# Where TensorE's groups of rows and its other work stand in a block

## The chip, the cores and the metric

The kernel runs on one core of one Trainium2 chip, in one launch. The metric is device microseconds of one execution. Before the change it is 13932.96 us, the median of 3 runs (13930.92 to 13934.58).

## The reference, cut to what matters

Four graph layers, each followed by a residual sum and a layer norm, over 8 images of 2048 nodes with 128 features; `adj` is 8 x 2048 x 2048, f32.

```python
x = _layernorm(x + L0(x, adj, W, b))        # D^-1/2 (adj + I) D^-1/2 x W^T + b
# layer 1, the attention:
mask = where(adj > 0, 0, -1e22)
q, k = x @ WQ, x @ WK
h = relu(q[:, None, :, :] + k[:, :, None, :])        # 2048 x 2048 x 128 for each image
score = einsum('bijd,d->bij', h, p)
x = _layernorm(x + softmax(score + mask) @ x)
x = _layernorm(x + L2(x, adj, weight, bias))         # like L0
x = _layernorm(x + L3(x, adj, W, b))
```

Most of the work is `score`: for each of the 16384 rows i of all images, relu(q + k_i) is a tile of 128 features x 2048 nodes, and its sum weighted by p over the features is one row of scores.

## The kernel before, in words

An image is c, from FIRST (-1) to LAST (6) in the program's count, before them OPENING and after them CLOSING. Each has 16 blocks t of 128 score rows, and each block 32 groups g of four rows; a place is a number t * 32 + g. All five engines (TensorE, VectorE, ScalarE, GpSimd, and SyncE for DMAs) walk the places of the image in the same written order (`attention`, one for each engine), each with its own queue, and semaphores alone tie them. In each place an engine first does the other work that the tables put there (`side`, line 547 SyncE, 744 GpSimd, 866 ScalarE, 1018 VectorE, 1196 TensorE), then its part of the group.

A group is either a scalar group ("A": ScalarE makes all four rows with ACTIVATE, f32, line 908) or a packed group ("D": VectorE, line 1088, and GpSimd, line 688, make rows that hold a pair of f16 values in each f32 word, from a split of q and k). `makers` (line 274) says who makes which row: "DDPP" two by VectorE and two by GpSimd, "DPPP" one and three (`THIRD_ROWS`), and in `LENT_ROWS` GpSimd makes a row of a scalar group. TensorE's `score_rows` (line 1229) adds a group to four banks of PSUM, with one f32 matmul for a row and bank in a scalar group and two f16 matmuls in a packed one. The rows stand in two rings, one for each kind of group, each with RING = 2 groups: rows of a group may be written when TensorE has read the group of that kind two before (`rows_used`, lines 686, 902, 1086). `KINDS`, `GROUP_NO` and `MADE` (lines 337 to 347) count groups and rows, so that every wait follows from the tables.

The last block's softmax lies over the next block's groups. At place 1, behind its rows of group 1, VectorE reads the four banks and adds the mask (`masked_scores`, line 1031); TensorE's group 0 overwrites bank by bank and waits for each read (line 1237). ScalarE makes the exponentials at EXP_AT; TensorE turns the weights (TURN_AT), ScalarE copies them (COPY_IN, between the first and the second row of a scalar group), TensorE multiplies them with x (MULTIPLY_AT); VectorE takes the norm's inputs at NORM_AT, GpSimd the root at ATT_ROOT_AT, VectorE writes at OUTPUT_AT; the next mask is loaded at MASK_LOAD_AT and made at MASK_AT.

In the same blocks the other layers of the neighbouring images are worked off. Units: half tiles of `adj` of the image after the next are loaded, turned by TensorE at SLOTS (7 in a block, two for a unit, from block 0 to block 8 or the first place of block 9), copied by ScalarE at EVICT (`copy_unit`, 801) and summed for the degrees at SUM_UNIT (810). Steps: layer2 in blocks 2 to 5, layer3 in 6 to 9, layer0 in 10 to 13, one step of 512 nodes in a block. A step adds 16 pieces of turned `adj` (PIECES_AT, line 1149, each loaded four ahead by SyncE, line 479), itself (SELF_AT), is copied by ScalarE (TURNED_AT, 830), projected by TensorE (PROJECT_AT, 1171), summed by VectorE (SUM_AT, 972), its root taken by GpSimd (ROOT_AT, 662) and normalised by VectorE (NORM_OUT_AT, 993). GpSimd scales the inputs at SCALE_AT (705) and adds the bias at BIAS_AT (723); in block 9 it also takes the roots of the degrees (692 to 742). QK gives the places at which q and k of a layer0 step are made, split and stored.

In the first image (c = -1) blocks 0 to 8 have units and no steps; in the last (c = 6) there are no units, and steps in blocks 2 to 9 alone. `units_in(c, t)` (268) is true where a unit's first half has its slot in block t: the last unit, 31, has places 62 and 63 of 7 a block, so its first half lies in block 8.

Before, the scalar groups of a block are 2, 5, 7, 10, 13, 15, 18, 21, 23, 26, 29, 31, and where there are units 5 is packed instead.

## Time and profile before

| | us |
|---|---|
| median of 3 runs | 13932.96 |
| the profiled execution | 13921.96 |
| its span, first to last instruction | 13920.2 |
| TensorE busy | 12944.8 (93%) |
| VectorE busy | 12353.1 (89%) |
| ScalarE busy | 12465.2 (90%) |
| GpSimd busy | 11710.4 (84%) |

"Busy" is the union of an engine's instructions, without its waits. The span holds 194 us of opening before the first score group and 180 us of closing after the last. TensorE's matmuls overlap at their ends by some 0.2 us, so the time of a group is best read from its start to the next start. DMA queues are busy for 21% of the span.

### The profile page before, as it was taken

To read this page: it belongs to the slowest core of one execution; us is meant where nothing else is said; L and a number is where in the kernel's file an instruction comes from. 1 tells how busy PE (TensorE), PEld (TensorE's weight loads), DVE (VectorE), ACT (ScalarE), POOL (GpSimd) and SP (SyncE) were. 2 spreads that over 40 slices of the span, in tenths; PEclk is the share of its full clock that TensorE was granted. 3 is DMA by queue.
4 is the path that set the end of the run, shared out by engine and by line. 5 is a ranking of instruction groups with operands and counts; after the bars stand their busy time and mean duration, and the time that the engine had idled before them with its cause. 6 is when DMAs were issued, how large, how long until landed. Compare 5 with 4: busy or idle time off the path is not lost.

```text
span 13920.2 us, 320252 instructions
## 1 busy us (share of the span) xinstructions
PE 12944.8 (93%) x143877; PEld 6304.3 (45%) x143877; DVE 12353.1 (89%) x8531; ACT 12465.2 (90%) x8292; POOL 11710.4 (84%) x6447
## 2 busy tenths in 40 slices
PE   7889989999899998999989999899998999999998
PEld 3444434444444444444444444444444444444443
DVE  6998998889988899888998889988899888998995
ACT  5999998899988999889998899988998889999994
POOL 4888888888888888888888888888888888888884
PEclk9999999999999999999999999999999999999999
DMA  4111112221122212222122211222112222111103
GB/s 143 52 46 48 52 57 82 86 64 48 61 82 89 61 43 65 85 88 61 38 74 82 87 57 45 68 85 84 56 45 73 82 83 62 36 47 56 43 16 110
DMA packets 752100, 918.85 MB, mean 66 GB/s; under 512 B 62608, under 2 KB 511120, under 8 KB 748688
## 3 DMA queue, kind: packets, MB, share of 16 engines
q1 hardware_dynamic: 750736, 898.36, 21.0%
q8 instruction: 1138, 18.64, 0.6%
q14 instruction: 226, 1.85, 0.0%
HBM read 705.23 MB, written 184.55 MB: 64 GB/s over the span
## 4 chain that ended last, share of the span: by engine, by line
PE 57%; ACT 18%; DVE 17%; POOL 6%; issue 2%; DMA 1%; SPq 0%; POOLq 0%; DVEq 0%; ACTq 0%
PE score L1247 42%; ACT scalar_rows L908 16%; DVE pair_rows L1088 15%; PE acc L1163 8%; POOL pair_rows L688 5%; PE turn L1134 3%; PE acc L1224 2%; PE acc L1181 1%; DVE q_pair L1016 0%; DMA piece<-adj_turned 0%; DVE gx L997 0%; PE acc L1169 0%; ACT q_pair L808 0%; PE turn L1193 0%; ACT att_turned L884 0%
## 5 line engine op out<-in xcount | busy, mean ns | idle before, releaser
L688 POOL TENSOR_SCALAR pair_rows<-q_pair,k_pair_cols 128x2050 f32<-128x2050 f32 x5628 | 11036.4, 1980 | 1855.6 <-PE score L1247 1827.5
L1088 DVE TENSOR_SCALAR pair_rows<-q_pair,k_pair_cols 128x2050 f32<-128x2050 f32 x4864 | 11076.7, 2341 | 1287.0 <-PE score L1247 1272.6
L908 ACT ACTIVATE scalar_rows<-q_f,k_cols 128x2048 f32<-128x2048 f32 x5808 | 11159.1, 2004 | 231.9 <-PE score L1247 222.0
L1247 PE MATMUL score<-pair_rows,unit_window 128*32 128x512 f16 x83936 | 5467.1, 396 | 713.7 <-DVE pair_rows L1088 560.6
L1247 PE MATMUL score<-scalar_rows,sign_window 128*32 128x512 f32 x46464 | 5424.5, 596 | 153.4 <-ACT scalar_rows L908 152.1
L1247 PEld LDWEIGHTS score<-pair_rows,unit_window 128*32 128x32 bf16 x83936 | 2873.8, 97 | 3452.7 <-issue 1043.0
L1247 PEld LDWEIGHTS score<-scalar_rows,sign_window 128*32 128x32 f32 x46464 | 1810.9, 110 | 2981.2 <-issue 2602.2
L1163 PE MATMUL acc<-piece,q_f 128*128 128x512 f32 x2944 | 1411.8, 602 | 17.0 <-DMA piece<-adj_turned 15.3
L808 ACT ACTIVATE q_pair<-turn 128x512 f32<-128x512 f32 x448 | 262.1, 585 | 765.5 <-PE turn L1134 765.5
L1163 PEld LDWEIGHTS acc<-piece,q_f 128*128 128x128 f32 x2944 | 502.6, 190 | 529.9 <-issue 469.1
L1224 PE MATMUL acc<-x,att_turned 128*128 128x128 f32 x4096 | 560.1, 280 | 0.0
L1224 PEld LDWEIGHTS acc<-x,att_turned 128*128 128x128 f32 x4096 | 505.6, 194 | 57.3 <-issue 57.3
L884 ACT ACTIVATE att_turned<-turn 128x512 f32<-128x512 f32 x512 | 301.4, 589 | 115.5 <-PE turn L1134 115.2
L1134 PEld LDWEIGHTS turn<-ident,att 128*128 128x128 f32 x2048 | 222.8, 145 | 321.4 <-issue 316.2
L1134 PE MATMUL turn<-ident,att 128*128 128x128 f32 x2048 | 347.9, 294 | 3.8 <-ACT att L880 3.1
L1040 DVE CUSTOM_DVE_ANT_0 att<-score,att 128x512 f32<-128x512 f32 x512 | 323.1, 685 | 11.7 <-PE score L1247 11.5
L1134 PE MATMUL turn<-ident,q_pair 128*128 128x128 f32 x1920 | 296.9, 279 | 27.7 <-DMA q_pair<-in_adj_dram 20.4
L1029 DVE TENSOR_SCALAR att<-att 128x2050 f32<-128x2050 f32 x128 | 291.7, 2279 | 0.0
L1134 PEld LDWEIGHTS turn<-ident,q_pair 128*128 128x128 f32 x1920 | 219.9, 142 | 122.3 <-issue 94.8
L880 ACT ACTIVATE att<-att,row_parts 128x2048 f32<-128x2048 f32 x128 | 256.4, 2003 | 12.9 <-DVE row_parts L1044 12.9
L821 ACT ACTIVATE y_turned<-q_pair 128x1024 bf16<-128x1024 f32 x224 | 237.0, 1058 | 7.1
L818 ACT ACTIVATE y_turned<-q_pair 128x1024 bf16<-128x1024 f32 x224 | 235.1, 1049 | 0.0
(101 smaller groups left out, 2664.9 us busy)
## 6 DMA issues: line engine op xcount, KB each, us to landing
piece<-adj_turned SPq DMA_DIRECT2D x1472, 256.0 KB, 2.8
q_pair<-in_adj_dram SPq DMA_DIRECT2D x240, 512.0 KB, 4.6
adj_turned<-q_pair SPq DMA_DIRECT2D x224, 512.0 KB, 4.9
att<-in_adj_dram SPq DMA_DIRECT2D x128, 820.0 KB, 4.9
att<-in_adj_dram SPq DMA_DIRECT2D x128, 204.0 KB, 5.1
q_f<-in_adj_dram SPq DMA_DIRECT2D x16, 512.0 KB, 5.5
gx<-in_x_dram SPq DMA_DIRECT2D x32, 256.0 KB, 3.9
adj_turned<-pair_rows SPq DMA_DIRECT2D x8, 1024.0 KB, 11.3
```

Of the source, the lines that this page charges most:

```text
L688: ins = pool.tensor_scalar(slot_row(n, g, u), pairs_of(c + 1), 3.0e38, k_pair_cols[:, t % 2, QUAD * u + g:QUAD * u + g + 1], ALU.min, ALU.max)
L808: nc.scalar.activation(stage(c)[:, k * BANK:(k + 1) * BANK], turn[1][:], ACT.Copy).then_inc(turn_free[1], 1)
L880: nc.scalar.activation(att, att, ACT.Exp, bias=neg_max, accum_out=row_sum).then_inc(exp_ready, 1)
L884: nc.scalar.activation(att_turned[:, cc % 2, :], turn[0][:], ACT.Copy).then_inc(turn_free[0], 1)
L908: ins = nc.scalar.activation(slot_row(n, g, u)[:, 0:N], q_of(c + 1), ACT.Relu, bias=k_cols[:, t % 2, QUAD * u + g:QUAD * u + g + 1])
L1029: nc.vector.tensor_scalar(att_wide[:, 0:N + 2], in_parts(att_wide), 0.0, NEG_INF, ALU.is_le, ALU.mult).then_inc(mask_ready, 1)
L1040: nc.vector.tensor_tensor_reduce(out=part, in0=score[:, cc, :], in1=part, scale=1.0, scalar=-3.0e38, op0=ALU.add, op1=ALU.max, accum_out=b ...
L1088: ins = nc.vector.tensor_scalar(slot_row(n, g, u), pairs_of(c + 1), k_pair_cols[:, t % 2, QUAD * u + g:QUAD * u + g + 1], None, ALU.max)
L1134: ins = nc.tensor.transpose(turn[k][:, j * P:(j + 1) * P], src(j), ident[:])
L1163: nc.tensor.matmul(acc[1][:], scaled(c)[:, i, :], turned, start=(i == 0), stop=(i == T - 1)) \
L1224: ins = nc.tensor.matmul(acc[0][:, 0:D], att_turned[:, cc % 2, j * P:(j + 1) * P], x1[:, cc * PER + j, :], start=(cc == 0 and j == 0), sto ...
L1247: ins = nc.tensor.matmul(score[QUAD * u:QUAD * (u + 1), cc, :], (unit_window if pair else sign_window)[:, QUAD - 1 - g:2 * QUAD - 1 - g], ...
```

## The change

The tables are written anew. A block's sort is "steps" (with a step, units or not), "units" or "plain" (neither), and "roots" is for block 9 where it has units; each sort has its own scalar groups and its own `THIRD_ROWS`. Step blocks have ten scalar groups (2, 5, ..., 23, 27, 31), unit blocks 11, plain blocks 12; where a step block has units rows of scalar groups are not lent any more. TensorE's other work stands in front of groups 1, 4, 7, 10, 13, 16, 19, 22, 25 and 29, and the places of the other engines' parts are moved with it. ScalarE does the exponentials, the copies of weights, of units and of q and k between the second and the third row of its group (`copies`, MID_ROW = 2), at places without a scalar group where they stand. The diff, cut to its core:

```diff
...
-    N_ACT = 12
-    SCALAR_GROUPS = [(a * GROUPS + GROUPS - 2) // N_ACT for a in range(N_ACT)]
-    LEFT_OUT = 5
+    SCALAR_GROUPS = {"steps": (2, 5, 8, 11, 14, 17, 20, 23, 27, 31),
+                     "units": (2, 5, 8, 11, 14, 17, 20, 23, 26, 29, 31),
+                     "plain": (2, 5, 8, 11, 14, 17, 19, 22, 24, 27, 29, 31)}
...
-    SLOTS = [0, 6, 10, 14, 18, 23, 28]
-    EVICT = {0: 4, 6: 9, 10: 13, 14: 17, 18: 22, 23: 27, 28: 31}
-    SUM_UNIT = {0: 3, 6: 8, 10: 12, 14: 16, 18: 21, 23: 25, 28: 33}
+    SLOTS = [1, 4, 10, 19, 22, 25, 29]
+    EVICT = {1: 5, 4: 8, 10: 14, 19: 23, 22: 27, 25: 31, 29: 34}
+    SUM_UNIT = {1: 6, 4: 9, 10: 15, 19: 18, 22: 28, 25: 32, 29: 35}
-    PIECES_AT = {-4: [0, 1, 2], 0: [3, 4, 5], 1: [6], 4: [7], 10: [8, 9], 14: [10], 18: [11], 23: [12, 13, 14, 15]}
-    SELF_AT, TURNED_AT, PROJECT_AT, SUM_AT, ROOT_AT, NORM_OUT_AT, STORE_AT = 18, 28, 28, 31, 33, 40, 41
-    SCALE_AT = {"layer2": [-25, -20, -15, -10], "layer3": [-5, -3, -1, 11], "layer0": [-5, -3, -1, 16]}
-    BIAS_AT, FIRST_LOAD_AT = 20, -8
-    QK = {"turn": 46, "copy": 49, "q": 50, "q_out": 54, "k": 55, "q_store": 56, "q_split": 58, "k_out": 59,
-          "q_high": 61, "k_store": 61, "q_pair_store": 62, "k_split": 76, "k_high": 78, "k_pair_store": 79}
-    X1_AT, X2_AT, X0_AT = 28, 34, 45
+    PIECES_AT = {-7: [0, 1, 2, 3], -3: [4, 5, 6, 7], 1: [8, 9], 4: [10], 7: [11], 13: [12], 16: [13], 19: [14, 15]}
+    SELF_AT, TURNED_AT, PROJECT_AT, SUM_AT, ROOT_AT, NORM_OUT_AT, STORE_AT = 16, 24, 22, 26, 28, 30, 31
+    SCALE_AT = {"layer2": [-25, -20, -15, -10], "layer3": [-8, -7, -6, 2], "layer0": [-8, -7, -6, 6]}
+    BIAS_AT, FIRST_LOAD_AT = 20, -12
+    QK = {"turn": 39, "copy": 43, "q": 42, "q_out": 46, "k": 45, "q_store": 48, "q_split": 49, "k_out": 49,
+          "q_high": 53, "k_store": 51, "q_pair_store": 54, "k_split": 56, "k_high": 60, "k_pair_store": 61}
+    X1_AT, X2_AT, X0_AT = 25, 30, 34
...
-        TURN_AT = {6: 0, 10: 1, 14: 2, 18: 3}
-        COPY_IN = {10: 0, 13: 1, 18: 2, 23: 3}
-        MULTIPLY_AT = {10: 0, 14: 1, 18: 2, 23: 3}
-        MASK_AT, EXP_AT, NORM_AT, ATT_ROOT_AT, OUTPUT_AT = 24, 5, 27, 28, 31
-        MASK_LOAD_AT, K_LOAD_AT = 19, 21
+        TURN_AT = {4: 0, 7: 1, 10: 2, 13: 3}
+        COPY_IN = {8: 0, 11: 1, 14: 2, 17: 3}
+        MULTIPLY_AT = {7: 0, 10: 1, 13: 2, 16: 3}
+        MASK_AT, EXP_AT, NORM_AT, ATT_ROOT_AT, OUTPUT_AT = 22, 5, 20, 21, 24
+        MASK_LOAD_AT, K_LOAD_AT = 14, 21
+        MID_ROW = 2
-        SPARE_AT = 9
-        THIN = (8, 9, 11, 12, 14)
-        THIRD_ROWS = {(True, True): (1, 25, 30), (True, False): (1, 25), (False, True): (1, 9, 25, 30), (False, False): (1, 25)}
-        LENT_ROWS = [(18, 3), (7, 3)]
+        ROOTS_BLOCK = 9
+        THIRD_ROWS = {"steps": (1, 3, 21, 24, 28), "units": (1, 3, 21, 25), "roots": (1, 28), "plain": (1, 3, 21, 28)}
+        LENT_ROWS = [(11, 3), (23, 3)]
+
+        def sort_of(c, t):
+            if units_in(c, t) and t == ROOTS_BLOCK:
+                return "roots"
+            return "steps" if step_in(c, t) else "units" if units_in(c, t) else "plain"
         def kinds(c, t):
-            return ["A" if g in SCALAR_GROUPS and (g != LEFT_OUT or not units_in(c, t)) else "D" for g in range(GROUPS)]
+            groups = SCALAR_GROUPS[{"roots": "units"}.get(sort_of(c, t), sort_of(c, t))]
+            return ["A" if g in groups else "D" for g in range(GROUPS)]
...
         def makers(c, t, g):
-                lent = LENT_ROWS[:1 if step_in(c, t) else 2] if units_in(c, t) else []
-                return "".join("P" if (g, u) in lent else "A" for u in range(P // QUAD))
-            if units_in(c, t) and t == SPARE_AT and g in THIN:
-                return "DDDP"
-            return "DPPP" if g in THIRD_ROWS[units_in(c, t), step_in(c, t)] else "DDPP"
+                return "".join("P" if sort_of(c, t) == "units" and (g, u) in LENT_ROWS else "A" for u in range(P // QUAD))
+            return "DPPP" if g in THIRD_ROWS[sort_of(c, t)] else "DDPP"
...
         def scored(n):
-            return groups_through(n - 1, SCALAR_GROUPS[-1]) + RING
+            return groups_through(n - 1, GROUPS - 1) + RING
...
-            def side(c, place):
+            def copies(c, place):
                 for k in range(2):
                     for u in units_where(c, lambda u: evict_place(2 * u + k) == place):
                         copy_unit(c, u, k)
+                queries_keys(c, place)
+
+            def side(c, place):
-                queries_keys(c, place)
...
                     n = block_of(c, t)
-                    if before and g == EXP_AT:
-                        exponentials(n)
                     side(c, place)
                     if KINDS[n, g] == "A":
...
                         act.wait_ge(rows_used["A"], GROUP_NO[n, g] + 1)
-                        for u in range(P // QUAD):
-                            if before and u == 1 and g in COPY_IN:
+                    for u in range(P // QUAD):
+                        if u == MID_ROW:
+                            if before and g == EXP_AT:
+                                exponentials(n)
+                            if before and g in COPY_IN:
                                 copy_weights(c * T + (T + t - 1), COPY_IN[g])
-                            if MAKERS[n, g][u] != "A":
-                                continue
+                            copies(c, place)
+                        if MAKERS[n, g][u] == "A":
                             ins = nc.scalar.activation(slot_row(n, g, u)[:, 0:N], q_of(c + 1), ACT.Relu,
                                                        bias=k_cols[:, t % 2, QUAD * u + g:QUAD * u + g + 1])
+                    if KINDS[n, g] == "A":
+                copies(OPENING, place)
...
+                copies(CLOSING, place)
```
## Rows read from the trace of the kernel before

**Rows 1.** The page's part 1: busy us, share of the span, instructions.
```profile
PE 12944.8 (93%) x143877; PEld 6304.3 (45%) x143877; DVE 12353.1 (89%) x8531; ACT 12465.2 (90%) x8292; POOL 11710.4 (84%) x6447
```

**Rows 2.** Busy PE, PEld, DVE, ACT, POOL; PEclk; blocks 0-1, 2-8, 9, 10-13, 14-15; first, last.
```profile
3576.43:3788.21 211.78, 184.91 (x2213) 88.15 (x2212) 195.26 (x115) 192.12 (x141) 187.59 (x102) 0.99 0.22 67
3788.21:4562.95 774.74, 731.01 (x8013) 368.57 (x8012) 685.66 (x486) 680.62 (x499) 656.30 (x361) 0.99 0.28 84
4562.95:4675.30 112.35, 103.67 (x1113) 49.53 (x1112) 91.55 (x67) 97.60 (x60) 99.69 (x62) 0.97 0.20 60
4675.30:5092.99 417.69, 410.23 (x4495) 201.32 (x4494) 372.83 (x272) 391.29 (x234) 359.54 (x198) 1.00 0.19 57
5092.99:5293.25 200.26, 181.00 (x2158) 82.45 (x2158) 194.33 (x119) 192.91 (x114) 168.64 (x90) 0.97 0.10 34
...
194.00:1129.20 935.20, 808.76 (x9852) 381.90 (x9852) 873.08 (x487) 844.16 (x615) 820.80 (x433) 0.98 0.16 49
12351.90:13170.50 818.60, 808.78 (x8921) 399.03 (x8924) 728.66 (x526) 767.56 (x441) 715.39 (x395) 1.00 0.18 53
```

**Rows 3.** TensorE's timeline in block 3 of the second image: start, us, instruction.
```profile
3897.50 2.03 PE L1247 MATMUL score<-pair_rows,unit_window 128*32 128x512 f16 x32
...
3902.35 3.65 PE L1247 MATMUL score<-scalar_rows,sign_window 128*32 128x512 f32 x32
3905.78 2.06 PE L1247 MATMUL score<-pair_rows,unit_window 128*32 128x512 f16 x32
...
3913.26 2.04 PE L1247 MATMUL score<-pair_rows,unit_window 128*32 128x512 f16 x32 [2.41 <-DVE pair_rows L1088]
...
3917.77 2.03 PE L1247 MATMUL score<-pair_rows,unit_window 128*32 128x512 f16 x32 [1.45 <-DVE pair_rows L1088]
3919.60 3.64 PE L1247 MATMUL score<-scalar_rows,sign_window 128*32 128x512 f32 x32
...
3928.07 3.01 PE L1247 MATMUL score<-pair_rows,unit_window 128*32 128x512 f16 x32 [2.47 <-DVE pair_rows L1088]
...
3975.54 3.60 PE L1163 MATMUL acc<-piece,q_f 128*128 128x512 f32 x8
```

**Rows 4.** VectorE's timeline around the same block.
```profile
3893.27 0.68 DVE L1040 CUSTOM_DVE_ANT_0 att<-score,att 128x512 f32<-128x512 f32 x1
...
3895.83 0.16 DVE L1044 TENSOR_REDUCE row_parts<-bank_max 128x1 f32<-128x4 f32 x1
3899.57 18.14 DVE L1088 TENSOR_SCALAR pair_rows<-q_pair,k_pair_cols 128x2050 f32<-128x2050 f32 x8 [3.59 <-PE score L1247]
...
3971.61 2.28 DVE L1029 TENSOR_SCALAR att<-att 128x2050 f32<-128x2050 f32 x1
...
3996.20 1.13 DVE L979 SCALAR_TENSOR_TENSOR acc<-acc,dis_use,gx 128x128 f32<-128x128 f32 x4
```

**Rows 5.** GpSimd's timeline, block 3 and block 9.
```profile
3899.64 7.83 POOL L688 TENSOR_SCALAR pair_rows<-q_pair,k_pair_cols 128x2050 f32<-128x2050 f32 x4 [1.40 <-PE score L1247]
...
4556.84 1.05 POOL L667 TENSOR_TENSOR rstd<-var_eps,minus_half 128x4 f32<-128x4 f32 x1
...
4587.54 2.92 POOL L738 TENSOR_TENSOR dis_new<-deg_sum,minus_half 128x16 f32<-128x16 f32 x1 [0.15 <-POOL dis_hold L732]
...
4628.20 1.28 POOL L726 TENSOR_TENSOR gx<-gx,bias_layer 128x512 f32<-128x512 f32 x1
```

**Rows 6.** ScalarE's timeline, four rows of a scalar group.
```profile
3890.61 7.68 ACT L908 ACTIVATE scalar_rows<-q_f,k_cols 128x2048 f32<-128x2048 f32 x4
```

**Rows 7.** TensorE's busy time on the tile acc, block 3.
```profile
3897.50:4009.57 112.07, 21.52 (x81) 0.98 0.29 87
```

**Rows 8.** TensorE's busy time on the tile turn, block 3.
```profile
3897.50:4009.57 112.07, 7.23 (x44) 0.98 0.29 87
```

**Rows 9.** All engines over group 9 of block 3; PEclk is the granted clock.
```profile
3928.07:3931.01 2.94, 2.94 (x32) 1.00 (x33) 2.94 (x2) 0.00 (x0) 1.55 (x1) 0.63 0.02 6
```

More of the change, by code:

```diff
@@ L47, in build @@
     PITCH = PART + 2
-    assert PARTS % 2 == 1 and PART * PARTS == N + 2 and PART % 2 == 0 and LEFT_OUT in SCALAR_GROUPS
+    assert PARTS % 2 == 1 and PART * PARTS == N + 2 and PART % 2 == 0
     HALF = N // 2
```

## The prediction

> **What bounds the kernel now.** I read the page's busy shares first, then the busy time of stretches, then the timelines of single engines. The shares [rows 1] look like four engines that are all nearly full: TensorE 93%, GpSimd 84%. The reader is to see that this average names no bound. The stretches of the second image [rows 2] do: blocks 2 to 8 take 774.74 us with TensorE busy 731.01, blocks 0 and 1 take 211.78 with 184.91, blocks 14 and 15 take 200.26 with 181.00, but blocks 10 to 13 take 417.69 with 410.23. So TensorE waits in three stretches and is the bound in the fourth. In block 3 TensorE takes groups in order [rows 3]: a scalar group (all rows by ScalarE, f32) from 3902.35 to 3905.78, 3.43 us; a packed group (f16 pairs) from 3917.77 to 3919.60, 1.83 us. It stands still before groups 5, 6 and 9, each time for VectorE's rows.
>
> Why there is a rule that the trace bears out. Each kind of group has two slots, so an engine may start a packed group's rows only when TensorE has read the packed group two before. VectorE makes a row in 18.14/8 = 2.27 us [rows 4], GpSimd in 7.83/4 = 1.96 [rows 5], ScalarE in 7.68/4 = 1.92 [rows 6]; a packed group of two rows each costs VectorE 4.53. Groups 3, 4, 5, 6, 8 and 9 are six packed groups with one scalar group among them: 27.2 us of VectorE, while TensorE with its other work needs about 17. Count from the start of group 0: group 3's slot is free at 1.83, its rows are ready at 6.4, group 4's at 10.9, group 5's at 15.4, and TensorE wants group 5 at 13.1: 2.3 us late, where the trace has 2.41 [rows 3]. The same walk gives 1.5 at group 6, where the trace has 1.45. I use this walk for the changed order.
>
> **The change part by part.** (1) Fewer scalar groups. Counting the code's tables over all 128 blocks: 1473 scalar groups become 1347, 126 fewer, and TensorE saves 126 x (3.43 - 1.83) = 202 us. Rows go from 5808/4864/5712 (ScalarE/VectorE/GpSimd) to 5346/4902/6136. ScalarE loses 462 x 1.92 = 887 us, VectorE gains 38 x 2.27 = 86, GpSimd gains 424 x 1.96 = 831 on its 11710.4 [rows 1]. The "roots" sort never applies: no unit starts in block 9, so block 9 is a step block with 49 GpSimd rows.
>
> (2) The order. In a step block that also carries units (2 to 8) TensorE's other work is the same: 21.52 + 7.23 = 28.75 us in block 3 [rows 7, 8], less 1.1 of a clock drop (below) and 0.6 where one piece of it runs into the next, 27.0. It is now cut into ten bundles, by the instructions in each 1.7 (place 22) to 4.0 (places 25 and 29: four pieces, 3.60 [rows 3], and the change-over). TensorE's minimum is 22 x 1.83 + 10 x 3.43 + 27.0 = 101.6 us. One cycle (packed, bundle, packed, scalar) takes about 9.7 us, VectorE needs 4 x 2.27 = 9.1 in it and GpSimd 7.8. A packed group is ready 4.5 us after its slot is free and wanted 8 us after: the stalls at groups 5, 6 and 9 go. What is late next? The last two cycles have three packed groups each, and the sides of VectorE and GpSimd stand there.
>
> Laid end to end from the block's start, TensorE wants group 18 at 57.5, 19 at 61.8, 21 at 67.1, 22 at 70.6, 24 at 75.9, 25 at 81.7, 26 at 83.5, 28 at 88.8, 29 at 94.6, 30 at 96.4, and frees a slot 1.8 after each. GpSimd: group 18's slot (that of 15) is free at 49.1, its rows are ready at 53.0; 19's at 57.9; the bias at place 20, 1.28 [rows 5]; group 21 (three rows) 65.2; root of the attention 0.8; 22 at 69.9; 24 (three) 75.8 against 75.9 wanted; 25 at 79.7; 26 at 83.6 against 83.5; the layer's root 1.4 (1.05 [rows 5] and its addition); 28 (three) 90.8 against 88.8, moved by what 26 was late. VectorE: 19 at 58.5, its inputs' norm 1.1, one row, mask 2.28 [rows 4], 22 at 68.7 (wanted 70.6), 24 at 71.4, 25 at 76.9, the layer's sums 2.4 (1.13 [rows 4] and the statistics of the same tiles), 26 at 84.0, 0.5 late. Together 2.1 us, and 0.2 at group 30.
>
> (3) The block's end. VectorE makes the next block's groups 0 and 1 before it reads the scores. Now two packed groups (29, 30) stand before scalar group 31, so group 0's slot is free only 5.27 us before 31 ends. VectorE makes two rows and one, 6.80: it begins to read 1.53 us after the end. Its four reads take 2.5 (from 3893.27 to before 3895.83 [rows 4]), the last ends at 4.0, and TensorE needs a quarter of 1.83 behind it: group 0 ends at 4.5 instead of 1.83, 2.7 us late. Before, group 0's slot was that of group 28, with a scalar group behind it, and VectorE began to read at 3893.27, over 4 us ahead of group 0 at 3897.50 [rows 3, 4]. A lead is thus lost that had cost nothing. After the sorts "units" and "plain" a scalar group still lies between 28 and 30, and nothing is lost.
>
> So a step block with units takes 101.6 + 2.1 + 0.2 + 2.7 + 0.7 (what the same sum leaves unexplained in block 3 before) = 107.3. Block 2 follows a unit block: 104.6. Block 5 has three of GpSimd's scalings moved to places 24 to 26, where it has no slack: 109.8. Sum 750.9 for 774.7.
>
> (4) Block 9: GpSimd has 49 x 1.96 = 96 and the degree roots, 3 x 2.92 [rows 5], with degrees, scalings, bias and roots about 16.7: 112.7, of which the blocks beside take some 2.5: 110 for 112.35.
>
> (5) Blocks 10 to 13 had 7.5 us of TensorE idle in 417.69 [rows 2]; now each saves 3.2 of TensorE and pays about 5 (the 2.7, and 2.3 with VectorE's key split now at place 24): 104.9, 107.4, 107.4, 105.0 = 424.7.
>
> (6) Unit and plain blocks. Scalar groups stay 11 and 12, two rows a block go from VectorE to GpSimd. Blocks 0 and 1 have ScalarE busy 192.12 and VectorE 195.26 [rows 2]; VectorE drops by 4 x 2.27 = 9, so ScalarE, and in block 1 GpSimd's scaling, is last: 98.5 + 101.5 = 200. Blocks 14 and 15 stay with ScalarE (192.91 of 200.26): 199.
>
> (7) ScalarE's copies amid its rows, SyncE's issues, piece loads. I cost them at nothing: ScalarE loses three rows (5.8 us) in blocks 2 to 8 and 15 in blocks 10 to 13. The copy after a bundle falls in the middle of a scalar group whose slot was freed before that bundle, so it waits under 1 us. The nearest lead is 3 us: TensorE's projection at place 22 waits for the copy at place 24, behind group 23's rows (ready at 66.2, wanted at 69.3). Without that cover each us late is a us of the block. The pieces at 25 and 29 fill all four buffers, with 9 us between them. Moved scale, bias and store places pass only instructions counted above. Bounds: -2 us a block (copies that no longer hold ScalarE) to +3; I take 0, as 15 us of freed ScalarE time lie behind it.
>
> **The sum.** Middle image: -11.8 - 23.8 - 2.4 + 7.0 - 1.3 = -32.3, six times -194. First image, blocks 0 to 8: 935.20 [rows 2] to 9 x 99 = 891; its other blocks +3: -41. Last image, blocks 2 to 9: 818.60 [rows 2] to 101.1 + 6 x 103.8 + 2.5 + 103 = 829.4: +11. Together -224 us. From the profiled execution, 13921.96, that is 13698; from the median 13932.96, 13709. I say 13700.
>
> **The clock.** Behind the stall at group 9 the granted clock was 0.63 over that group and it took 2.94 us instead of 1.83 [rows 9]: 1.1 us lost on the lower level, 1.2 GHz. The Trainium skill (TensorE: Matmul & The Clock Gate, section "HAM oscillation — how this bites in real kernels") says that an engine which pauses between bursts is throttled again and begins each burst at the low clock; the trace agrees for this pause. It speaks against the new stalls, and is the third rival.
>
> **Rivals.** TensorE bound: no lateness in the step blocks at all. Then blocks 2 to 8 take 102.4 each, 9 108, 10 to 13 101 to 103.5: the sum is -568, 13354. For: TensorE then has the largest minimum. Against: (3) follows from the order alone.
>
> GpSimd bound, the other side: from group 18 to 30 GpSimd has 23 rows and 3.5 us of sides, 48.6, in 49.1 of TensorE; its margin at group 24 is 0.1 us. Any delay there passes whole to the block's end. It decides from 224/84 = 2.7 us in each of the 84 step blocks; at 4 us more the time is 14034. For: that margin, and that GpSimd's work grows most. Against: the 2.7 of (3) gives it time in each block.
>
> Clock: the two new stalls each draw a drop of 1.1 us: 84 x 1.1 = 92 for one, 185 for both: 13790 to 13883. For: 2.7 us is as long as the pause at group 9. Against: over blocks 2 to 8, with three or four pauses each, the mean granted clock was 0.99 [rows 2].
>
> **How the numbers follow.** Forecast 0.54 (13620 to 13790), TensorE bound 0.14, clock 0.16, GpSimd bound 0.16. The range reaches halfway to the first and takes in the clock: 13540 to 13925. About 0.2%, 28 us, can be told from no change. Faster: 0.54 + 0.14 + 0.13 of the clock's = 0.81; same: 0.03 of the clock's (where it meets other lateness) and 0.02 of GpSimd's; slower: 0.14 of GpSimd's.
>
> **What would show it.** Blocks 2 to 8 near 107, no idle before groups 5, 6, 9, idle of about 2.7 before or in group 0 behind step blocks that ends with the score reads, and 2 before 26 and 28; blocks 10 to 13 no shorter; TensorE's score time down by 202. Wrong it would be if group 0 starts at once, or if TensorE waits for ScalarE at places 22 to 24.

## The result and the profile after

The changed kernel takes 13831.28 us, the median of 4 runs (13828.59 to 13832.56), against 13931.94 (13928.39 to 13934.58): a ratio of 0.9928, 95% interval 0.991 to 0.9945. The forecast was 13700. The kernel is faster, by 101 us (0.7%) where 232 were forecast, 131 less. The profiled execution took 13831.39 us, its span 13829.3.

First the page's part 1 of the changed kernel, which answers to [rows 1].

```profile
PE 12828.3 (93%) x143877; PEld 6139.5 (44%) x143877; DVE 12493.5 (90%) x8569; ACT 11622.9 (84%) x7830; POOL 12551.1 (91%) x6871
```

Instructions moved as counted: ScalarE has lost 842 us (forecast 887), VectorE gained 140 (86), GpSimd gained 841 (831). TensorE is the line to look at. The forecast took 202 us off its busy time and 22 off its idle time, which for the span would have been 13920.2 - 224 = 13696; 133 are missing. TensorE lost 116.5 of busy time, and its idle time rose from 13920.2 - 12944.8 = 975.4 to 1001.0, by 25.6. So 85.5 of the 133 lie in TensorE's own time and 47.6 in waits.

Next the same image as in [rows 2] (it is the third in order of time, 1 in the program's count), by the same stretches of blocks, with the same columns; behind the "..." blocks 0 to 8 of the first image and blocks 2 to 9 of the last.

```profile
3530.11:3732.96 202.85, 187.95 (x2220) 92.07 (x2216) 184.28 (x105) 190.59 (x140) 190.97 (x104) 0.98 0.24 73
3732.96:4488.45 755.49, 719.75 (x8016) 350.05 (x8012) 690.81 (x491) 643.48 (x476) 698.92 (x383) 1.00 0.29 88
4488.45:4602.65 114.20, 103.56 (x1116) 47.27 (x1117) 98.58 (x71) 86.28 (x57) 112.09 (x68) 0.97 0.19 58
4602.65:5036.61 433.96, 403.76 (x4489) 190.18 (x4490) 407.80 (x293) 334.81 (x205) 401.29 (x220) 0.99 0.18 52
5036.61:5230.64 194.03, 178.07 (x2153) 83.26 (x2156) 181.86 (x109) 187.66 (x111) 175.81 (x93) 0.98 0.10 33
...
200.85:1093.43 892.58, 812.79 (x9853) 386.71 (x9854) 831.64 (x467) 845.10 (x612) 853.43 (x450) 0.98 0.17 51
12226.86:13075.40 848.54, 798.08 (x8916) 380.52 (x8912) 787.16 (x561) 654.92 (x379) 797.10 (x438) 0.99 0.17 50
```

| stretch | before | forecast | after | off by |
|---|---|---|---|---|
| blocks 0, 1 | 211.78 | 200 | 202.85 | +2.9 |
| blocks 2 to 8 | 774.74 | 750.9 | 755.49 | +4.6 |
| block 9 | 112.35 | 110 | 114.20 | +4.2 |
| blocks 10 to 13 | 417.69 | 424.7 | 433.96 | +9.3 |
| blocks 14, 15 | 200.26 | 199 | 194.03 | -5.0 |
| first image, 0 to 8 | 935.20 | 891 | 892.58 | +1.6 |
| last image, 2 to 9 | 818.60 | 829.4 | 848.54 | +19.1 |

The middle images' five rows come to +16 an image, 96 for six. The last image as a whole adds 25, the first 3, the opening, which the forecast did not price and which went from 194 to 200.9, adds 7. The reader is to see where in the table ScalarE's column falls behind: in block 9, in 10 to 13 and in the last image it is busy for 76 to 77% of the time, while GpSimd (98% in block 9) and VectorE (94% in 10 to 13) are nearly full. All of these are step blocks with ten scalar groups in which no unit begins.

TensorE's longest lists of waits, before and after (what waited, on whom; us in total, times, longest us):

```profile
PE score L1247 <- DVE pair_rows L1088: 560.6, 342, 4.5
PE score L1247 <- ACT scalar_rows L908: 152.1, 120, 2.6
PE score L1247 <- POOL pair_rows L688: 132.4, 96, 7.4
PE score L1247 <- DVE bank_max L1040: 16.4, 15, 1.5
```

```profile
PE score L1256 <- POOL pair_rows L691: 335.1, 377, 3.2
PE score L1256 <- DVE pair_rows L1097: 267.4, 156, 21.7
PE score L1256 <- DVE bank_max L1049: 183.5, 84, 2.5
PE score L1256 <- ACT scalar_rows L914: 78.1, 70, 2.1
```

The stalls for VectorE's rows are less than half of what they were; those at groups 5, 6 and 9 of blocks 2 to 8 are gone, as forecast. In their place stand the 84 late score reads at block starts (bank_max) and GpSimd.

One such block start, TensorE and then VectorE in the changed kernel (start us, us, instruction, idle before it and what ended it):

```profile
3837.67 1.10 PE L1256 MATMUL score<-scalar_rows,sign_window 128*32 128x512 f32 x8
3841.21 2.38 PE L1256 MATMUL score<-pair_rows,unit_window 128*32 128x512 f16 x32 [2.43 <-DVE bank_max L1049]
```

```profile
3833.60 6.86 DVE L1097 TENSOR_SCALAR pair_rows<-q_pair,k_pair_cols 128x2050 f32<-128x2050 f32 x3 [1.46 <-PE score L1256]
3840.38 0.68 DVE L1049 CUSTOM_DVE_ANT_0 att<-score,att 128x512 f32<-128x512 f32 x1
```

VectorE makes three rows in 6.86 us and reads first at 3840.38, 1.6 us behind the end of group 31 at 3838.78. The forecast had 6.80 and 1.53. (The first line shows the tail of group 31 alone.) Compare [rows 4], where the first read lay 4 us ahead of group 0.

### The profile page after: what moved, and what is told of

Read it like the earlier page. It is cut to its first block, busy times and chain, and to the rows that moved or that the text cites. A ratio compares the mean times of both kernels' runs of the same rounds, so it can differ in the third digit from the quotient of the medians.

```text
span 13829.3 us, 320336 instructions
## 1 busy us (share of the span) xinstructions
PE 12828.3 (93%) x143877; PEld 6139.5 (44%) x143877; DVE 12493.5 (90%) x8569; ACT 11622.9 (84%) x7830; POOL 12551.1 (91%) x6871
## 4 chain that ended last, share of the span: by engine, by line
PE 49%; POOL 18%; ACT 14%; DVE 13%; issue 4%; DMA 1%; SPq 0%; DVEq 0%; POOLq 0%; ACTq 0%
PE score L1256 36%; POOL pair_rows L691 16%; ACT scalar_rows L914 13%; DVE pair_rows L1097 11%; PE acc L1172 7%; PE turn L1143 3%; PE acc L1233 3%; DMA adj_turned<-q_pair 1%; DVE q_pair L1025 1%; POOL dis_new L741 0%; DMA piece<-adj_turned 0%; ACT att L885 0%; PE turn L1202 0%; ACT y_turned L824 0%; ACT y_turned L821 0%
## 5 line engine op out<-in xcount | busy, mean ns | idle before, releaser
L691 POOL TENSOR_SCALAR pair_rows<-q_pair,k_pair_cols 128x2050 f32<-128x2050 f32 x6094 | 11956.0, 1982 | 947.8 <-PE score L1256 909.5
L1097 DVE TENSOR_SCALAR pair_rows<-q_pair,k_pair_cols 128x2050 f32<-128x2050 f32 x4902 | 11207.0, 2341 | 1022.9 <-PE score L1256 1002.4
L914 ACT ACTIVATE scalar_rows<-q_f,k_cols 128x2048 f32<-128x2048 f32 x5346 | 10318.4, 2000 | 1354.0 <-PE score L1256 1345.0
L1256 PE MATMUL score<-pair_rows,unit_window 128*32 128x512 f16 x87968 | 5774.6, 397 | 788.8 <-POOL pair_rows L691 335.1
L1256 PE MATMUL score<-scalar_rows,sign_window 128*32 128x512 f32 x42768 | 4942.6, 594 | 79.9 <-ACT scalar_rows L914 78.1
L1256 PEld LDWEIGHTS score<-pair_rows,unit_window 128*32 128x32 bf16 x87968 | 2808.3, 97 | 4010.4 <-issue 1623.5
L1256 PEld LDWEIGHTS score<-scalar_rows,sign_window 128*32 128x32 f32 x42768 | 1711.9, 110 | 2531.2 <-issue 2196.1
L811 ACT ACTIVATE q_pair<-turn 128x512 f32<-128x512 f32 x448 | 261.7, 584 | 542.7 <-DMA adj_turned<-q_pair 540.9
L885 ACT ACTIVATE att<-att,row_parts 128x2048 f32<-128x2048 f32 x128 | 256.2, 2001 | 17.9 <-DVE row_parts L1053 16.7
## 6 DMA issues: line engine op xcount, KB each, us to landing
adj_turned<-pair_rows SPq DMA_DIRECT2D x8, 1024.0 KB, 11.3
```

Of the source, the lines that this page charges most:

```text
L691: ins = pool.tensor_scalar(slot_row(n, g, u), pairs_of(c + 1), 3.0e38, k_pair_cols[:, t % 2, QUAD * u + g:QUAD * u + g + 1], ALU.min, ALU.max)
L811: nc.scalar.activation(stage(c)[:, k * BANK:(k + 1) * BANK], turn[1][:], ACT.Copy).then_inc(turn_free[1], 1)
L885: nc.scalar.activation(att, att, ACT.Exp, bias=neg_max, accum_out=row_sum).then_inc(exp_ready, 1)
L914: ins = nc.scalar.activation(slot_row(n, g, u)[:, 0:N], q_of(c + 1), ACT.Relu, bias=k_cols[:, t % 2, QUAD * u + g:QUAD * u + g + 1])
L1097: ins = nc.vector.tensor_scalar(slot_row(n, g, u), pairs_of(c + 1), k_pair_cols[:, t % 2, QUAD * u + g:QUAD * u + g + 1], None, ALU.max)
L1256: ins = nc.tensor.matmul(score[QUAD * u:QUAD * (u + 1), cc, :], (unit_window if pair else sign_window)[:, QUAD - 1 - g:2 * QUAD - 1 - g], ...
```

## Experiments

Ratios are against the kernel before; "after" is the changed kernel's 13831.28. The runs come from four chips, on which the kernel before has medians of 13925 to 13936 us, so a difference of some 15 us between two runs is not safe by itself.

**e1: the late reads alone.** VectorE reads the scores behind its rows of group 0, not behind group 1's.

```diff
-        MASKED_AT = (1, 1)
+        MASKED_AT = (0, 1)
```

> One number is changed: VectorE reads the four banks of scores behind its rows of group 0 instead of behind its rows of group 1. Theory (the order of VectorE's queue holds TensorE's group 0 behind each step block): group 0's slot is free 5.27 us before group 31 ends, two rows take 4.53, so the reads begin before the block's end and the idle of 2.4 us in front of group 0 in the changed kernel, in 84 blocks, goes, with most of the clock drops behind it. Where GpSimd and VectorE have room (blocks 2 to 8 of the middle images, busy 99 of 107) 2 us a block are kept, 1 to 1.5 elsewhere: 13831 falls by 120 to 190, to about 13680. Rival (that idle only stands where a block limited by GpSimd pays what it owes): the idle moves to groups 1, 3 and 28 and the time falls by less than 40.

Measured 13692.3 us, ratio 0.983 (0.9815 to 0.9845), 139 less than after. VectorE in the same kind of block start, then TensorE:

```profile
3799.59 4.60 DVE L1097 TENSOR_SCALAR pair_rows<-q_pair,k_pair_cols 128x2050 f32<-128x2050 f32 x2 [1.46 <-PE score L1256]
3804.11 0.68 DVE L1049 CUSTOM_DVE_ANT_0 att<-score,att 128x512 f32<-128x512 f32 x1
```

```profile
3804.95 2.39 PE L1256 MATMUL score<-pair_rows,unit_window 128*32 128x512 f16 x32 [0.18 <-DVE bank_max L1049]
```

Two rows stand ahead of the reads instead of three, and the stall at group 0 goes from 2.43 to 0.18. Blocks 2 to 8 fall from 755.5 to 740.4 us and the stall before group 28 stays (1.7). So term (3) was there and is worth about 140. That is less than 84 x 2.7 = 227: in blocks 10 to 13 taking it away brings 3.0 us of 434.0, and TensorE's waits for GpSimd's and VectorE's rows rise in the whole run, from 335.1 to 379.8 and from 267.4 to 310.9.

**e2: eleven scalar groups in step blocks without units alone.**

```diff
+                     "late": (2, 5, 8, 11, 14, 17, 20, 23, 26, 29, 31),
-        THIRD_ROWS = {... "plain": (1, 3, 21, 28)}
+        THIRD_ROWS = {... "plain": (1, 3, 21, 28), "late": (1, 3, 21, 25)}
+            if step_in(c, t) and not units_in(c, t):
+                return "late"
```

> Step blocks without units (blocks 9 to 13 of a middle image, 10 to 13 of the first, 2 to 9 of the last) get eleven scalar groups, those of the sort units, and GpSimd's third rows at 1, 3, 21, 25; step blocks with units keep ten. Theory (ten scalar groups there overload GpSimd, 111.8 busy of 113.2 in block 9, and VectorE, 103.2 of 109.6 in blocks 11 to 13, while ScalarE is busy 81 to 87): GpSimd loses 3 rows and VectorE 1 in such a block, two packed groups no longer stand in front of group 31, and block 9 falls by about 6, blocks 10 to 13 by about 4 each, those of the last image by 2.5: 13831 falls by 150 to 200, to about 13655. Rival (the loss there comes from the ten bundles or the clock, not from the rows): TensorE has 1.6 us more in each of the 42 blocks and the time rises by some 30 to 70.

Measured 13691.72, ratio 0.983 (0.9815 to 0.9845), 140 less where 150 to 200 were expected. Blocks 2 to 8, 9 and 10 to 13 of the same image, and blocks 2 to 9 of the last:

```profile
3700.07:4456.19 756.12, 721.12 (x8017) 352.82 (x8013) 690.64 (x491) 643.05 (x476) 699.10 (x383) 0.99 0.29 88
4456.19:4567.41 111.22, 102.78 (x1116) 47.51 (x1120) 96.20 (x70) 89.56 (x58) 105.73 (x65) 0.98 0.20 60
4567.41:4988.06 420.65, 406.09 (x4493) 193.26 (x4490) 398.29 (x289) 364.52 (x221) 378.17 (x208) 1.00 0.18 54
12113.03:12931.79 818.76, 801.63 (x8916) 387.02 (x8912) 767.87 (x553) 710.25 (x410) 751.74 (x415) 1.00 0.17 52
```

Where nothing was changed (2 to 8) the time stays. Blocks 10 to 13 are 13.3 us shorter although TensorE has 2.3 us more to do, the last image's stretch 29.8. So these blocks lose by having ten scalar groups. The edit also puts a scalar group back between 28 and 30, which takes the late reads away; but e1, which does that alone, brings 3.0 us in blocks 10 to 13 and 12.4 in the last image's stretch, so the larger part lies in the rows. The gain of block 9 was smaller than expected: GpSimd is still busy for 105.7 of its 111.2 us.

**e3: eleven in all step blocks.**

```diff
-    SCALAR_GROUPS = {"steps": (2, 5, 8, 11, 14, 17, 20, 23, 27, 31),
+    SCALAR_GROUPS = {"steps": (2, 5, 8, 11, 14, 17, 20, 23, 26, 29, 31),
-        THIRD_ROWS = {"steps": (1, 3, 21, 24, 28), ...
+        THIRD_ROWS = {"steps": (1, 3, 21, 25), ...
```

> All step blocks get eleven scalar groups (2, 5, ..., 23, 26, 29, 31) and third rows at 1, 3, 21, 25: this undoes the ten scalar groups and leaves the rest of the change. Theory (the ten groups cost, by their two cycles of three packed groups, what they save): as in the run with eleven in the late blocks, and in blocks 2 to 8, 107.8 on average, TensorE has 1.6 us more, GpSimd 3 rows fewer, and the stalls of 2.4 in front of group 0 and 1.7 in front of group 28 go: about 2 us less each in 42 blocks, 13831 falls by 230 to 290, to about 13570. Rival (TensorE is the bound in blocks 2 to 8, so each scalar group costs 1.6 us there): the time in these blocks rises by 1.6, and the whole is 70 or more above the run with eleven in the late blocks alone.

Measured 13560.06, ratio 0.9736 (0.972 to 0.9752), 271 less than after. TensorE's busy time and waits, and blocks 2 to 8:

```profile
PE 12866.4 (95%) x143877; PEld 6167.4 (45%) x143877; DVE 12291.5 (91%) x8485; ACT 12236.0 (90%) x8166; POOL 12059.3 (89%) x6619
```

```profile
PE score L1256 <- POOL pair_rows L691: 266.4, 302, 3.2
PE score L1256 <- DVE pair_rows L1097: 179.4, 119, 21.3
```

```profile
3679.94:4416.86 736.92, 727.07 (x8016) 350.37 (x8015) 673.79 (x484) 692.83 (x503) 657.52 (x362) 1.00 0.30 90
```

84 scalar groups more should cost TensorE 84 x 1.6 = 134 us by their lengths; its busy time rises by 38, and its waits fall by 309. With 29 and 31 both scalar, one of them stands again between packed groups 28 and 30, the lead of the reads is back, and bank_max is gone from the head of the list.

This is 366 us under the kernel before, which has 11 scalar groups in step blocks with units and 12 in those without. So the new places, with nearly the old number of scalar groups, bring more than the whole forecast, and going on to ten takes 271 of it back.

**e11: twelve.** The other side of the dose.

```diff
+    SCALAR_GROUPS = {"steps": (2, 5, 8, 11, 14, 17, 19, 22, 24, 27, 29, 31),
+        THIRD_ROWS = {"steps": (1, 3, 21, 28), ...
```

> Twelve scalar groups in all step blocks (those of the sort plain, with its third rows). Theory (the number of scalar groups has a best value, where ScalarE and the pair of VectorE and GpSimd are late alike): ScalarE makes 48 rows, 92 us, and in blocks 2 to 8 17 us of other work, so it is the bound there near 110; blocks 10 to 13 change by less than 2 from 105: 13560 rises by 150 to 250, to about 13750. Rival (TensorE is the bound with eleven): each scalar group costs 1.6 us in 84 blocks, and 13560 rises by about 134, the same in blocks 10 to 13 as in 2 to 8.

Measured 13853.96, ratio 0.9949 (0.9932 to 0.9966): 294 more than eleven, more than was expected. Blocks 2 to 8, and what TensorE's turns of half tiles of `adj` wait for:

```profile
3734.29:4513.99 779.70, 744.27 (x8017) 351.84 (x8016) 643.04 (x470) 745.34 (x531) 630.55 (x348) 0.99 0.27 85
```

```profile
PE turn L1143 <- ACT q_pair L811: 152.6, 102, 3.7
```

ScalarE, at 96% in that stretch, is now late with its copies of units. The rival has a part in it: TensorE is busy for 17.2 us more there than in e3, but the stretch is 42.8 longer. Ten, eleven and twelve groups give 13831, 13560 and 13854: for all step blocks together eleven is a minimum between two different limits.

**e4 and e8: the copies in front of the rows.** ScalarE's copies and exponentials come ahead of all rows of their group, with ten groups (e4) and with eleven (e8). They still stand behind the wait for the group's slot; before the change they stood ahead of it, and the copies of weights between the first and the second row, an order that no run takes back.

```diff
-        MID_ROW = 2
+        MID_ROW = 0
```

> One number is changed: ScalarE does the exponentials and copies before the first row of its group, not between the second and the third (MID_ROW 0 for 2). Theory (ScalarE has 10 to 25 us of slack in a block, so where its copies stand is off the path): within 30 us of 13831. Rival (the copies amid the rows are what lets the new order run): ScalarE waits for TensorE's turns with its group's rows behind the wait, and the time rises by 1 us or more a block, 130 in all.

> Eleven scalar groups in step blocks, and ScalarE's exponentials and copies before the first row of their group (MID_ROW 0). With ten groups this edit cost 128 us, in blocks 2 to 8, where ScalarE waited 488 us for the maxima of the scores with its rows of group 5 behind the wait. Theory (that wait is the late read of the scores, so the middle place only covers what the pair 29, 30 makes late): with eleven groups the edit costs less than 40: below 13600. Rival (the place amid the rows is worth as much by itself, by TensorE's turns that the copies wait for): 80 to 130 again, 13640 to 13690.

Measured e4 13958.76, ratio 1.0023 (1.0013 to 1.0032), 128 more than after; e8 13692.42, 0.9831 (0.9814 to 0.9847), 132 more than e3. Both theories said it would matter little; the rivals had the price, 130. The cause that they name, TensorE's turns, is the smaller part: ScalarE waits 116.9 us for them in e4 and 96.4 in e8. ScalarE's and TensorE's waits in e4:

```profile
ACT att L885 <- DVE row_parts L1053: 488.0, 61, 11.3
```

```profile
PE score L1256 <- ACT scalar_rows L914: 240.4, 181, 3.7
```

At place 5 the exponentials need VectorE's maxima. In front of the rows ScalarE stands for them up to 11.3 us; in the middle it waits 16.7 us for them in the whole run (after). The rows behind are then late for TensorE, most at groups 5, 8 and 11: 240.4 us against 78.1. But the wait for the maxima is not what the price hangs on. In e8 the reads come early, that wait is 7.9 us in the whole run, and the price is the same. ScalarE at place 5 of block 4 of the third image, and TensorE's wait, in e8:

```profile
3930.67 0.60 ACT L811 ACTIVATE q_pair<-turn 128x512 f32<-128x512 f32 x1 [5.77 <-DMA adj_turned<-q_pair]
3931.16 7.68 ACT L914 ACTIVATE scalar_rows<-q_f,k_cols 128x2048 f32<-128x2048 f32 x4
```

```profile
PE score L1256 <- ACT scalar_rows L914: 253.8, 181, 4.1
```

The copy of a unit waits for the DMA that stores the unit before it, and all four rows of group 5 stand behind. Of the 42 blocks 2 to 8 of the middle images, 24 have this wait; in the other 18 ScalarE comes late from the sums of a unit. TensorE waits for group 5 in all 42, 92.9 us together, against 0.3 in e3. So a part of the change that the forecast priced at nothing is worth 130.

**e12: GpSimd's third row of group 28 moved to group 12.**

```diff
-        THIRD_ROWS = {"steps": (1, 3, 21, 24, 28), ...
+        THIRD_ROWS = {"steps": (1, 3, 12, 21, 24), ...
```

> The changed kernel with ten scalar groups, and in step blocks GpSimd's third row moved from group 28 to group 12, where the walk gives it 1.8 us of room in a cycle; VectorE makes the row at 28. Theory (the stall of 1.7 in front of group 28 is GpSimd, with nine rows and a root behind one another): it goes, and 1 to 1.5 us a block are kept: 13831 falls by 70 to 120. Rival (VectorE then is late at 28 to 30, and reads the scores later still): within 30 us of 13831, the idle in front of group 0 longer than 2.4.

Measured 13814.81, ratio 0.9922 (0.9907 to 0.9937), 16 less than after, which is not safe by itself: the rival's time, though the stall at group 0 became shorter (2.0 us), not longer as the rival had it. TensorE at group 30 of block 3:

```profile
3943.23 2.03 PE L1256 MATMUL score<-pair_rows,unit_window 128*32 128x512 f16 x32 [1.83 <-DVE pair_rows L1097]
```

The stall of 1.7 for GpSimd at group 28 becomes one of 1.8 for VectorE at group 30. With ten scalar groups both engines are late at the block's end, and a row moved between them changes only the name.

**e5, e6, e7: one edit each on top of eleven groups.** e5 reads the scores first as in e1. e6 gives block 9, where GpSimd also takes the degree roots, 12 scalar groups and one third row. e7 moves VectorE's split of k from place 56 to 70.

```diff
+        MASKED_AT = (0, 1)
```

```diff
+                     "heavy": (2, 5, 8, 11, 14, 17, 19, 22, 24, 27, 29, 31)}
...
+        THIRD_ROWS = {... "heavy": (1,)}
...
+            if t == ROOTS_BLOCK and step_in(c, t) and not one_of(c, LAST):
+                return "heavy"
```

```diff
-          ... "k_split": 56, "k_high": 60, "k_pair_store": 61}
+          ... "k_split": 70, "k_high": 72, "k_pair_store": 73}
```

> Eleven scalar groups in all step blocks and the reads behind group 0's rows, both at once. Theory (the two runs took away one and the same stall, the late reads behind the pair 29, 30): with eleven groups a scalar group lies between 28 and 30 and VectorE reads early anyway, so the second edit gives nothing more: within 30 us of 13560. Rival (two separate costs, of rows and of reads): they add, and the time falls by 100 or more below 13560.

> Eleven scalar groups in step blocks, and in block 9 of images 0 to 5, where GpSimd takes the degree roots, twelve scalar groups (those of the sort plain) and one third row: GpSimd makes 41 rows there for 46. This is what the sort roots, which never applies, was near to. Theory (block 9 is bound by GpSimd's rows and roots): 110.4 falls by 4 to 7 in six images, 13560 by 25 to 40. Rival (GpSimd is late there because the three roots of 2.9 us stand between its rows and the ring holds two groups, so fewer rows don't help): within 15 us of 13560.

> Eleven scalar groups in step blocks, and VectorE's split of k moved from place 24 to place 6 of the next block (with its high half and its store behind it). Theory (the term of the blocks 10 to 13 was too small since VectorE has the splits beside mask, norms and sums between places 17 and 26): the stalls in front of group 24 (1.7) and 28 in blocks 11 to 13 go, about 2 us a block in 3 blocks of 7 images: 13560 falls by 30 to 50. Rival (GpSimd's third rows or TensorE hold these blocks): within 15 us.

Measured 13534.05 (0.9718; 0.9704 to 0.9733), 13523.93 (0.9712; 0.9697 to 0.9726) and 13545.7 (0.9727; 0.9713 to 0.9742): 26, 36 and 14 less than e3: e5 and e6 as the theory had it, e7 as its rival. The 14 alone would not be safe, but e7's blocks 10 to 13 take 416.7 us on the mean of the six middle images, for 420.7 in e3. Block 9 of e6:

```profile
4407.90:4513.39 105.49, 102.64 (x1120) 46.44 (x1119) 98.30 (x71) 99.26 (x63) 96.52 (x60) 1.00 0.21 63
```

It was 110.40 in e3 with GpSimd busy for 106.20. Taking 9.7 us of rows from GpSimd takes 4.9 us off the block: GpSimd bounded it, until TensorE, busy for 102.64, came near.

**e10: the split of k moved in the changed kernel.** The edit of e7 with ten groups.

> The changed kernel with ten scalar groups, and only VectorE's split of k moved from place 24 to place 6 of the next block. Theory (the walk had the blocks 10 to 13 too short because VectorE, 103.2 busy of 109.6 there, has the splits on top): the stalls at groups 24 and 26 (1.0 and 2.2) go in blocks 11 to 13, and 2.5 us a block in 3 blocks of 7 images: 13831 falls by 40 to 60. Rival (these blocks are held by the number of VectorE's and GpSimd's rows, wherever the splits stand): the stall moves to the place where the split now stands, and the time falls by less than 20.

Measured 13873.62, ratio 0.9963 (0.995 to 0.9976), 42 more than after; both expectations were wrong. The trace shows why, in block 14 of the fourth image: GpSimd's rows, VectorE, TensorE, and all 64 instances of the split's first operation (ns: shortest/median/longest).

```profile
6738.57 37.11 POOL L691 TENSOR_SCALAR pair_rows<-q_pair,k_pair_cols 128x2050 f32<-128x2050 f32 x19
```

```profile
6760.34 4.60 DVE L1097 TENSOR_SCALAR pair_rows<-q_pair,k_pair_cols 128x2050 f32<-128x2050 f32 x2 [0.68 <-PE score L1256]
6764.86 11.10 DVE L1019 TENSOR_SCALAR q_pair<-q_pair 128x512 int32<-128x512 int32 x1
6776.00 0.73 DVE L1025 TENSOR_TENSOR q_pair<-q_pair 128x512 f16<-128x512 f32 x1
```

```profile
6781.27 2.33 PE L1256 MATMUL score<-pair_rows,unit_window 128*32 128x512 f16 x20 [7.75 <-DVE pair_rows L1097]
```

```profile
L1019 DVE TENSOR_SCALAR q_pair<-q_pair x64: 404/427/11115, 118.4 to 11993.2; 128x512 int32<-128x512 int32 x64
```

An operation that takes 0.43 us takes 11.10 and ends 0.28 us after GpSimd's run of 19 rows without a pause ends (6738.57 + 37.11 = 6775.68). In the third image blocks 11 to 13 gain 2.7 us together, and block 14 goes from 99.1 to 107.4. The same stall, 7.7 to 7.8 us, stands in block 14 of the seven images that make q and k, 54 us in all. e7, which has the same edit, has it in none.

**e9 and e13: all four edits, and three.** e9 is e3 with the edits of e5, e6 and e7; e13 leaves e7's out.

> The four edits that made the time shorter, together: eleven scalar groups in step blocks, twelve and one third row in block 9, the split of k at place 6 of the next block, and the reads behind group 0. Theory (they take away stalls at different groups): 13560 less 26, 36 and 14, about 13485. Rival (the two last edits load VectorE at the same places 1 to 6): no better than 13515.

> Eleven scalar groups in step blocks, GpSimd's rows of block 9 lightened, and the scores read before VectorE's new rows; the split of k stays at places 56 to 61 as in the changed kernel. Theory: what kept all four edits together at 13522 was VectorE's split operation of k, which in its later place stands behind an unbroken run of GpSimd's rows (10.7 us in block 14, TensorE 7.8 us idle before group 6). Without that move block 14 has no such stall, its length goes back from 107.3 to about 100, blocks 11 and 12 go up from about 104.5 to 106.4, and the single gains add up: 13560 - 36 - 26 = 13498, between 13480 and 13510. Rival: the gains overlap in another place (reading first and a lighter block 9 give the same time twice), and the time is 13515 to 13530 as with all four.

Measured e9 13522.49 (13508.62 to 13532.39), ratio 0.9711 (0.9696 to 0.9725); e13 13503.57 (13494.57 to 13512.33), 0.9689 (0.9676 to 0.9703). In e9 block 14 has the stall of e10, 7.8 us, in each of the six middle images; in e13 the split's longest instance is back at 1.51 us:

```profile
L1020 DVE TENSOR_SCALAR q_pair<-q_pair x64: 414/427/1512, 118.6 to 11614.3; 128x512 int32<-128x512 int32 x64
```

The single gains (36 and 26) give 13498; e13 has 13504. They add up, and the misplaced split was what kept e9 from it: blocks 14 and 15 take 205.4 us in e9 on the mean of the middle images, 194.3 in e13. e13 has the lowest median of all, 3.1% under the kernel before.

## Why the forecast was right in sign and too large

**(1), TensorE's saving, mis-sized: 202 forecast, 116.5 measured.** This paragraph sorts the missing time by kind, the table above by place; the two overlap. The number of groups was right, their lengths were not the same in every place. In both traces I took each group from its start to the next instruction's start, less the idle time. An undisturbed f16 group ahead of an f32 one has 1.83 us in both kernels, an f32 group ahead of a packed one 3.43. But a group with a wait behind it takes 2.05 and 3.66, its whole length, since no next group begins ahead of its end (the profile models the ends of matmuls). Two groups of block 10 (TensorE, after):

```profile
4687.35 3.66 PE L1256 MATMUL score<-scalar_rows,sign_window 128*32 128x512 f32 x32
4692.74 2.04 PE L1256 MATMUL score<-pair_rows,unit_window 128*32 128x512 f16 x32 [1.73 <-POOL pair_rows L691]
```

4692.74 - 1.73 - 4687.35 = 3.66. Scalar groups with a wait of over 0.1 us behind them went from 79 to 317, packed ones from 406 to 304: (238 - 102) x 0.22 = 30 us. Groups with a bundle right behind them (2.00 and 3.60) went from 1020 to 1086: 66 x 0.17 = 11. The forecast also left out that 42 scalar groups in which GpSimd had made a row (3.03 us) became full ones (3.43): 42 x 0.40 = 17. TensorE's time at 1.2 GHz went from 283 to 324 us, half of the difference is 20. That is 78 of the 85; the rest was not traced further.

**(2), the step blocks with units: right within 0.7 us a block on average.** The stalls at groups 5, 6 and 9 are gone, those at 26 and 28 have 1.7 together in most blocks (forecast 2.1). Block 5 has 110.5 (109.8). Block 2 has 108.2 (104.6) and makes most of the difference.

**(3), the late reads: the stall right.** 84 of them, 2.43 us in the one shown (2.7 forecast with what follows in group 0). e1 takes them away and gains 139, not 227, since other lateness comes out in their place.

**(4), block 9: the bound right, the sum short.** GpSimd is busy for 112.09 of 114.20 us; I let its neighbours take 2.5 us, and they take next to none: blocks 8 and 10 have GpSimd at 92% or more too. e6 confirms the engine.

**(5) and the last image: the step that failed.** "Each saves 3.2 of TensorE and pays about 5" for blocks 10 to 13 left out what goes with a late block. These blocks are 9.3 us over the forecast in a middle image, 56 in six; with the 25 of the last image that is 81 of the 131. Block 11 takes 109.9 (forecast 107.4). Its listed waits are 0.7 at group 22, 1.0 at 24, 2.1 at 26 and 2.4 at the next block's start: 6.2, not 5. Behind the one at 26 the clock falls:

```profile
4795.74 3.21 PE L1256 MATMUL score<-pair_rows,unit_window 128*32 128x512 f16 x32 [2.13 <-DVE pair_rows L1097]
4798.69 4.13 PE L1256 MATMUL score<-scalar_rows,sign_window 128*32 128x512 f32 x32
```

```profile
4795.00:4801.00 6.00, 5.26 (x52) 0.72 0.01 3
```

The second fence gives 6 us around it: granted clock 0.72. The two groups take 3.21 and 4.13 where 2.04 and 3.66 are usual, 1.6 us more; with the 1.2 of the waits that is about the block's excess. At the lower level, 1.2 GHz, are 10 us of blocks 10 to 13 and 17 us of blocks 2 to 9 of the last image, none in either before. For the stalls that drew such a drop (33 of the 84 late reads did, see the clock rival) the trace agrees with the Trainium skill (TensorE: Matmul & The Clock Gate, section "HAM oscillation — how this bites in real kernels"): the burst behind a pause begins at the low clock. In the last image I priced blocks 3 to 8 at 103.8; they take 105.5 to 108.5. e2 shows the cause of both: a row moved off ScalarE, which had the time, onto VectorE and GpSimd, which had not, costs a wait in nearly every block. So the step that failed in the whole is the one from (1) to the span: a shorter minimum of TensorE was taken as time saved in step blocks, with the lateness priced too low. e3 gives 84 of the 126 groups back, costs TensorE 38 us of busy time and gains 271.

**(6)** was right in sum, 397 for 399, by luck: 2.9 over and 5.0 under.

**(7), copies and issues at nothing: the total hid two prices.** Placing the copies amid the rows is worth 128 to 132 us against placing them in front (e4, e8). And a copy was to wait under 1 us; in the changed kernel the copies of units wait 540.9 us for the DMA that stores the unit before:

```profile
ACT q_pair L811 <- DMA adj_turned<-q_pair: 540.9, 84, 10.8
```

Yet TensorE waits 0.3 us in all for group 5 of blocks 2 to 8 there: the two rows made ahead cover it. The forecast's walk assumed that ScalarE is on time; without that place it would not have been.

**The rivals.** TensorE as the bound with no lateness (13354) is refuted; of the 477 us between it and the changed kernel, eleven groups and earlier reads (e5) recover 297. GpSimd as the bound in step blocks held in block 9 alone; elsewhere it is late by 1.7, not by 4 more. The time lies in the clock rival's range, 13790 to 13883, but for the most part by other causes. That rival named 92 us for one drop at each of 84 stalls. 33 of the late reads drew one, and 26 lie at group 26; but before, 25 lay at group 9 and 13 each at groups 5 and 28. From 70 drops there are now 84, and of their cost the 20 us of (1) remain. The opening's 7 us were not looked into.

## What to carry to other kernels

Count what each engine has in a block of each kind before moving work off the one that looks busy on average. Here an eleventh scalar group in each step block gains 271 us, and a twelfth loses 294. A wait costs more than its row in the list: the end of the group before it (0.22 us) and, for a part of them, a clock drop (1.1 us in [rows 9], 1.6 in block 11). And the place of a short operation between long ones, which no busy time shows, can be worth as much as the whole change.

## What was not expected of the hardware

VectorE's `TENSOR_SCALAR` on 128x512 int32, from SBUF to SBUF, median 0.43 us, took 11.10 us in e10 while GpSimd ran rows without a pause, and ended with them; VectorE's rows of 128x2050 beside the same run take their usual 2.3. The Trainium skill (SBUF — State Buffer, section "Who interferes with whom") says that such an operation can, under conditions, use a second port pair that GpSimd also needs, and that whichever issues first holds it for its whole instruction while the other is blocked. In e10 the trace agrees on the block and differs on its length: GpSimd's rows are separate instructions of 1.96 us, and VectorE stood through five whole ones, until the run ended. But a run without a pause is not enough to explain it. In e7, with the same edit, the operation falls into such a run too (GpSimd, then VectorE, block 14 of the third image):

```profile
5039.31 26.02 POOL L691 TENSOR_SCALAR pair_rows<-q_pair,k_pair_cols 128x2050 f32<-128x2050 f32 x13 [0.98 <-PE score L1256]
```

```profile
5046.02 1.40 DVE L1019 TENSOR_SCALAR q_pair<-q_pair 128x512 int32<-128x512 int32 x1
```

There it takes 1.40 us and ends 0.28 us after the GpSimd row that was under way when it began, as the section has it; the run goes on for 18 us. What decides between the two is open.
